# A scatter loop in which VectorE builds its one-hot matrices for two groups at a time

## The chip, the cores and the metric

The kernel runs on one NeuronCore of a Trainium2 chip. The metric is the device time of one execution in microseconds. The core has five engines that matter here: TensorE (PE in the profile, its weight loads PEld), VectorE (DVE), ScalarE (ACT), GpSimd (POOL) and SyncE (SP), which issues the DMAs. Each engine works through its own queue in order and meets the others only at semaphores. What its sequencer does by itself (register arithmetic, waits) is listed with a q, as DVEq.

## The reference

Four graph layers run one after another over 512 nodes with 512 features and 16384 edges. The part that this change touches prepares two 512 x 512 matrices out of the edge list, for the first layer and for the later ones. Cut to that:

```python
# layer 0: edge weights as an attention bias
bias = full((n, n), -1e9); bias[diag, diag] = 0
bias = bias.at[dst, src].set(edge_weight)     # the last edge of a pair wins
scores = q @ k.T / sqrt(64) + bias            # softmax, 8 heads, projection, two layer norms
# layers 1 and 3: segment sums over the edges
sums = segment_sum(beta[dst], src)
neighbor_sum = segment_sum(x[src], dst)
# layer 2: attention masked by adj[src, dst] = 1
```

The edges come sorted by `dst`.

## The kernel before, in words

The edges are cut into 128 tiles of 128, and two tiles make a group: 64 groups (`NG`), four groups (`GI`) to a chunk, 16 chunks (`NI`). Since the edges are sorted by `dst`, a group touches only a window of 32 neighbouring destinations. For each group TensorE multiplies one-hot matrices of the sources with one-hot matrices of the destinations, and so gets two things in one PSUM bank: how many edges each (source, destination) pair has, and the sum of their weights, where an edge that a later one overrides has weight 0. Group q of a chunk always uses bank q, so TensorE can be at most four groups ahead of VectorE (it waits for `group_folded`, L1479).

VectorE brings each result into the bias matrix `W_SD` in two steps. `clear` (L1002) multiplies the window of `W_SD` by "count is zero", so that entries with an edge become zero. `fold` (L1009) adds the weight sums. The windows of neighbouring groups may overlap, so the order is strict: `fold` waits for its own `clear` (`bias_cleared`, L1008), and the next `clear` waits for the `fold` before it (`group_folded`, L1001). Where the window lies is known only when the kernel runs, so the address of each `clear` is worked out in registers, behind that wait. One register word carries the four window starts of a chunk; it is loaded behind the last `clear` of each chunk (`word_of`, L1016).

VectorE also makes the operands of TensorE, two chunks ahead. `dst_part` (L964) compares an iota with the keys of one group and writes a bf16 one-hot, `dst_hot`; the out and in shapes are 128 x 256 bf16. `weight_part` (L971) multiplies that by the edge weights and writes `weight_hot` in f32. For one group VectorE's order is: clear, dst_part, fold, weight_part. The first two chunks get theirs ahead of the loop, with one instruction for a whole chunk (`dst_hots` through L904, `weight_hots`, L958), so 14 chunks make operands inside the loop and the last two don't.

Beside it, TensorE works on score products (`beside`, L1468) and on a quarter of a value product per chunk (`value_pass`, L1492) for the attention that follows. ScalarE copies the counts out of PSUM (`take_counts`, L691), and GpSimd adds them into a count matrix `A_SD` (`add_counts`, L499), four additions per chunk. When the last group is folded, VectorE sets `bias_built`, and TensorE goes on with the transposes of the bias. In code, the loop takes `else` branches when a window is wider than 32; with this input they aren't run.

Of the kernel before, what the change touches and what calls it, by code (L numbers as in the profile page):

```python
# [8 lines left out]
ALU = mybir.AluOpType  # L9
# [3 lines left out]
P = 128  # L13
# [10 lines left out]
GI = 4  # L24
NI = NG // GI
CH = 2 * GI
# [150 lines left out]
def gnn_program(nc, a, out):  # L177

    ctx = ExitStack()
    with ctx:  # L180
        def sb(name, shape, dt=FP32):
            return ctx.enter_context(nc.sbuf_tensor(name, shape, dt))

        def sem(name):
            return ctx.enter_context(nc.semaphore(name))
# [67 lines left out]
        column_key = hf[:, 1472:1536].bitcast(BF16)  # L253
        last_weight = hf[:, 1536:1664]
# [7 lines left out]
        iota_2 = sb("iota_2", [P, P, 2], BF16)  # L262
# [11 lines left out]
        def slots(w):  # L274
            return w.rearrange("p (s q n j) -> p s q n j", s=2, q=GI, j=2)
# [3 lines left out]
        dst_hot = slots(xf[:, 1024:2048].bitcast(BF16))  # L279
        weight_hot = slots(RB[:, :, :].rearrange("p b n -> p (b n)"))  # L280
# [41 lines left out]
        dst_hot_ready = sem("dst_hot_ready")  # L322
        weight_hot_ready = sem("weight_hot_ready")
# [541 lines left out]
        def _(dve):  # L865
# [93 lines left out]
                                  weights.rearrange("p (q n j) -> p q n j", n=1, j=2).broadcast_to([P, GI, P, 2]),  # L959
                                  ALU.mult).then_inc(weight_hot_ready, GI)  # L960

            def dst_part(c, q):
                keys = column_key[:, c * CH + 2 * q:c * CH + 2 * q + 2]
                dve.tensor_tensor(dst_hot[:, c % 2, q, :, :], iota_2[:, :, :],  # L964
                                  keys.rearrange("p (n j) -> p n j", n=1).broadcast_to([P, P, 2]),
                                  ALU.is_equal).then_inc(dst_hot_ready, 1)

            def weight_part(c, q):
                weights = last_weight[:, c * CH + 2 * q:c * CH + 2 * q + 2]
                dve.wait_ge(dst_hot_ready, c * GI + q + 1)  # L970
                dve.tensor_tensor(weight_hot[:, c % 2, q, :, :], dst_hot[:, c % 2, q, :, :],  # L971
                                  weights.rearrange("p (n j) -> p n j", n=1).broadcast_to([P, P, 2]),
                                  ALU.mult).then_inc(weight_hot_ready, 1)

            for c in range(2):
                dst_hots(c, chunk(column_key, c))
# [16 lines left out]
            def window_start(word, q):  # L993
                return dve.snap((((word >> (7 * q)) & 127) * 4).with_bounds(min_val=0, max_val=N - WIN))

            def clear(g, q, base):

                win = W_SD[:, :, bass.ds(base, WIN)]

                dve.wait_ge(count_ready, g + 1)  # L1000
                dve.wait_ge(group_folded, g + GI)  # L1001
                dve.scalar_tensor_tensor(out=win, in0=group_bank[q][:, 0, :, :], scalar=0.0, in1=win,  # L1002
                                         op0=ALU.is_equal, op1=ALU.mult).then_inc(bias_cleared, 1)
                return win

            def fold(g, q, win):

                dve.wait_ge(bias_cleared, g + 1)  # L1008
                dve.tensor_tensor(win, win, group_bank[q][:, 1, :, :], ALU.add).then_inc(group_folded, 1)  # L1009
# [4 lines left out]
            with dve.If(wide < 1):  # L1014
                def word_of(c):
                    return dve.value_load(packed_i[0:1, c:c + 1], min_val=0, max_val=(1 << 28) - 1)  # L1016

                word = word_of(0)
                base = window_start(word, 0)
                for c in range(NI):  # L1020
                    g, more = c * GI, c + 2 < NI
                    for q in range(GI):
                        win = clear(g + q, q, base)
                        if q == GI - 1 and c + 1 < NI:
                            word = word_of(c + 1)
                        if q < GI - 1 or c + 1 < NI:
                            base = window_start(word, (q + 1) % GI)
                        if more:
                            dst_part(c + 2, q)
                        fold(g + q, q, win)  # L1030
                        if more:
                            weight_part(c + 2, q)
            with dve.Else():
                dve.wait_ge(early_ready, BEFORE)
                dve.tensor_copy(dst_rel, dstT).then_inc(rebuild_step, 1)
# [773 lines left out]
```

## Time and profile before

| | |
|---|---|
| time, median of 3 runs | 474.84 us (474.69 to 477.04) |
| the profiled execution, its own time | 475.59 us |
| span of that execution, first to last instruction | 473.6 us |
| mean granted TensorE clock | 0.990 of full speed |
| busy share: PE, DVE, ACT, POOL | 96%, 63%, 43%, 31% |
| scatter loop, first to last VectorE instruction | 58.9 to 135.7 us |

Times inside the trace count from the first instruction of the span. A start and a duration in a row of the timeline are those of one instruction, or of several merged ones with their count. The duration includes a tail in which the next instruction of the engine already runs, so two neighbours can overlap. A mark in brackets tells that the engine sat idle ahead of the instruction, and what ended this.

### The profile page before, as it was taken

To read this page: it belongs to the slowest core of one execution; us is meant where nothing else is said; L and a number is where in the kernel's file an instruction comes from. 1 tells how busy PE (TensorE), PEld (TensorE's weight loads), DVE (VectorE), ACT (ScalarE), POOL (GpSimd) and SP (SyncE) were. 2 spreads that over 40 slices of the span, in tenths; PEclk is the share of its full clock that TensorE was granted. 3 is DMA by queue.
4 is the path that set the end of the run, shared out by engine and by line. 5 is a ranking of instruction groups with operands and counts; after the bars stand their busy time and mean duration, and the time that the engine had idled before them with its cause. 6 is when DMAs were issued, how large, how long until landed. Compare 5 with 4: busy or idle time off the path is not lost.

```text
span 473.6 us, 7088 instructions
## 1 busy us (share of the span) xinstructions
PE 453.5 (96%) x2289; PEld 284.2 (60%) x2289; DVE 300.5 (63%) x639; ACT 202.4 (43%) x394; POOL 146.1 (31%) x159
## 2 busy tenths in 40 slices
PE   6999999999778999999999899999999999999995
PEld 2533366666647999444444688656755887444443
DVE  6779999998869775569404635858896400664116
ACT  5779967876449772222110245424341331012110
POOL 4299444433451007100001635645420450000000
PEclk9999999999899999999999999999999999999998
DMA  7900000000045006175410000001103100000002
GB/s 254 319 1 1 1 3 0 2 1 2 2 144 215 1 2 221 46 264 180 122 34 0 1 0 1 1 0 39 51 2 110 67 1 0 1 0 0 0 1 89
DMA packets 13602, 25.82 MB, mean 55 GB/s; under 512 B 896, under 2 KB 1280, under 8 KB 13568
## 3 DMA queue, kind: packets, MB, share of 16 engines
q1 hardware_dynamic: 13568, 25.38, 15.7%
q8 instruction: 20, 0.33, 0.3%
q14 instruction: 14, 0.11, 0.1%
HBM read 24.33 MB, written 1.05 MB: 54 GB/s over the span
## 4 chain that ended last, share of the span: by engine, by line
PE 85%; DVE 9%; issue 2%; ACT 2%; DVEq 1%; DMA 0%; SPq 0%
PE ring L1344 26%; PE banks L1545 6%; PE ring L1350 5%; PE banks L1485 4%; PE ring L1383 4%; PE ring L1670 3%; PE banks L1652 3%; PE banks L1643 3%; PE banks L1608 3%; PE banks L1686 3%; PE ring L1686 3%; PE ring L1770 3%; PE banks L1596 2%; DVE HH L919 2%; PE ring L1454 2%; PE ring L1492 2%
## 5 line engine op out<-in xcount | busy, mean ns | idle before, releaser
L1344 PE MATMUL ring<-G,WA 128*128 128x512 f32 x160 | 70.2, 593 | 0.5 <-ACT WA L624 0.5
L1344 PEld LDWEIGHTS ring<-G,WA 128*128 128x128 f32 x160 | 29.8, 190 | 35.5 <-issue 34.4
L499 POOL TENSOR_TENSOR A_SD<-A_SD,HH 128x128 f32 x64 | 31.7, 495 | 49.3 <-ACT HH L691 44.0
L1485 PE MATMUL banks<-RB,WB 128*128 128x128 f32 x256 | 44.6, 299 | 0.0
L638 ACT ACTIVATE sd<-mv,eps 128x1 f32<-128x1 f32 x32 | 9.4, 294 | 80.9 <-DVE mv L1121 78.6
L537 POOL TENSOR_TENSOR RB<-X,vec 128x512 f32<-128x512 f32 x8 | 10.0, 1265 | 99.9 <-DVE X L1143 72.6
L624 ACT ACTIVATE WA<-ring 128x512 f32<-128x512 f32 x42 | 24.2, 591 | 32.1 <-PE ring L1350 32.1
L1147 DVE TENSOR_TENSOR HH<-ring,RB 128x512 f32<-128x512 f32 x10 | 6.9, 691 | 47.5 <-PE ring L1344 42.9
L1485 PEld LDWEIGHTS banks<-RB,WB 128*128 128x128 f32 x256 | 36.2, 202 | 0.0
L1289 DVE TENSOR_REDUCE G<-ring 128x256 f32<-128x2048 f32 x8 | 18.3, 2292 | 24.4 <-PE ring L1670 24.4
L919 DVE TENSOR_REDUCE HH<-banks 128x6 f32<-128x768 f32 x32 | 29.2, 953 | 5.1 <-PE banks L1409 4.9
L1545 PE MATMUL banks<-VB,WA 128*128 128x64 f32 x256 | 29.4, 274 | 0.0
L1545 PEld LDWEIGHTS banks<-VB,WA 128*128 128x128 f32 x256 | 29.1, 192 | 0.0
L691 ACT ACTIVATE HH<-banks 128x128 f32<-128x128 f32 x64 | 17.6, 278 | 22.6 <-PE banks L1485 20.6
L971 DVE TENSOR_TENSOR RB<-X,HH 128x256 f32<-128x256 bf16 x56 | 26.3, 470 | 0.0
L583 POOL TENSOR_TENSOR G<-G 128x1024 f32<-128x1024 f32 x7 | 16.4, 2349 | 29.9 <-DVE G L1306 16.8
L727 ACT ACTIVATE G<-G,nmax 128x512 f32<-128x512 f32 x32 | 22.8, 715 | 5.4 <-DVE nmax L1065 5.4
L1065 DVE CUSTOM_DVE_ANT_0 G<-G,WA 128x512 f32<-128x512 f32 x32 | 22.3, 733 | 1.9 <-ACT WA L624 1.8
L964 DVE TENSOR_TENSOR X<-iota,HH 128x256 bf16<-128x256 bf16 x56 | 19.2, 343 | 5.3 <-issue 5.3
L1151 DVE SCALAR_TENSOR_TENSOR HH<-ring,rc,RB 128x512 f32<-128x512 f32 x7 | 5.3, 750 | 27.0 <-PE ring L1770 19.6
L1147 DVE TENSOR_TENSOR RB<-ring,vec 128x512 f32<-128x512 f32 x8 | 5.5, 690 | 26.3 <-PE ring L1344 26.3
L1350 PE MATMUL ring<-ident,G 128*128 128x128 f32 x128 | 17.8, 289 | 3.7 <-ACT G L727 2.4
(216 smaller groups left out, 958.0 us busy)
## 6 DMA issues: line engine op xcount, KB each, us to landing
WA<-in_wqkv SPq DMA_DIRECT2D x2, 1024.0 KB, 9.0
WB<-in_wo SPq DMA_DIRECT2D x2, 1024.0 KB, 8.1
WC<-in_w SPq DMA_DIRECT2D x2, 1024.0 KB, 7.7
G<-in_w SPq DMA_DIRECT2D x1, 2048.0 KB, 12.8
G<-in_w SPq DMA_DIRECT2D x2, 1024.0 KB, 6.8
WA<-in_xT SPq DMA_DIRECT2D x4, 256.0 KB, 4.6
WA<-in_wqkv SPq DMA_DIRECT2D x4, 256.0 KB, 5.5
vec<-in_g SPq DMA_DIRECT2D x4, 256.0 KB, 8.5
```

The costliest lines, as they stand in the source:

```text
L499: pool.tensor_tensor(win, win, cnt_g[:, q, :, :], ALU.add).then_inc(group_added, 1)
L624: ins = act.activation(dst, src, ACT.Copy, scale=scale)
L727: act.activation(probs[:, k, :], probs[:, k, :], ACT.Exp, bias=nmax[:, k:k + 1], scale=-1.0, accum_out=row_sums[:, k:k + 1]).then_inc(exp_ ...
L919: dve.tensor_reduce(later_of[:, 2 * (p % 2):2 * (p % 2) + 2, p // 2, :], bank_all[:, first:first + 2, 0:3 * P].rearrange("p r (c e) -> p r ...
L964: dve.tensor_tensor(dst_hot[:, c % 2, q, :, :], iota_2[:, :, :], keys.rearrange("p (n j) -> p n j", n=1).broadcast_to([P, P, 2]), ALU.is_e ...
L971: dve.tensor_tensor(weight_hot[:, c % 2, q, :, :], dst_hot[:, c % 2, q, :, :], weights.rearrange("p (n j) -> p n j", n=1).broadcast_to([P, ...
L1065: dve.tensor_tensor_reduce(out=probs[:, k, :], in0=probs[:, k, :], in1=B_DS[:, b, :], scale=-1.0, scalar=3.0e38, op0=ALU.add, op1=ALU.min, ...
L1344: last = nc.tensor.matmul(t[:, :], lhs(k), rhs_(k), start=(k == 0), stop=(k == n_k - 1))
L1350: last = nc.tensor.transpose(t[:, k * P:(k + 1) * P], block_of(k), ident[:, :])
L1485: last = nc.tensor.matmul(weights, src_wide[:, slot_, q, :, j], weight_hot[:, slot_, q, :, j], start=False, stop=(j == 1), skip_group_chec ...
L1545: last = nc.tensor.matmul(bank[b][:, g * HD:(g + 1) * HD], probsT[g % 2][:, m, b * P:(b + 1) * P], VB[:, m, g * HD:(g + 1) * HD], start=(m ...
L1686: last = nc.tensor.matmul(t, cols(w1, k, f % NB), XT[:, k, half * UN:(half + 1) * UN], start=(k == 0), stop=(k == NB - 1))
```

## The change

In the branch that runs, `dst_part` and `weight_part` are replaced by `dst_pair` and `weight_pair`, which do two groups in one instruction, and the place of these instructions changes. Before, a `dst_part` stood between each clear and its fold, and a `weight_part` behind the fold. Now each clear is followed by one pair instruction, then comes its fold, and nothing stands between a fold and the next clear. In a chunk c the four places hold:

- group 0: `weight_pair` for groups 2 and 3 of chunk c + 1
- group 1: `dst_pair` for groups 0 and 1 of chunk c + 2
- group 2: `weight_pair` for groups 0 and 1 of chunk c + 2
- group 3: `dst_pair` for groups 2 and 3 of chunk c + 2

```diff
-            def dst_part(c, q):
-                keys = column_key[:, c * CH + 2 * q:c * CH + 2 * q + 2]
-                dve.tensor_tensor(dst_hot[:, c % 2, q, :, :], iota_2[:, :, :],
-                                  keys.rearrange("p (n j) -> p n j", n=1).broadcast_to([P, P, 2]),
-                                  ALU.is_equal).then_inc(dst_hot_ready, 1)
-
-            def weight_part(c, q):
-                weights = last_weight[:, c * CH + 2 * q:c * CH + 2 * q + 2]
-                dve.wait_ge(dst_hot_ready, c * GI + q + 1)
-                dve.tensor_tensor(weight_hot[:, c % 2, q, :, :], dst_hot[:, c % 2, q, :, :],
-                                  weights.rearrange("p (n j) -> p n j", n=1).broadcast_to([P, P, 2]),
-                                  ALU.mult).then_inc(weight_hot_ready, 1)
+            def dst_pair(c, q):
+                keys = column_key[:, c * CH + 2 * q:c * CH + 2 * q + 4]
+                dve.tensor_tensor(dst_hot[:, c % 2, q:q + 2, :, :],
+                                  iota_2[:, :, :].rearrange("p (q n) j -> p q n j", q=1).broadcast_to([P, 2, P, 2]),
+                                  keys.rearrange("p (q n j) -> p q n j", n=1, j=2).broadcast_to([P, 2, P, 2]),
+                                  ALU.is_equal).then_inc(dst_hot_ready, 2)
+
+            def weight_pair(c, q):
+                weights = last_weight[:, c * CH + 2 * q:c * CH + 2 * q + 4]
+                dve.wait_ge(dst_hot_ready, c * GI + q + 2)
+                dve.tensor_tensor(weight_hot[:, c % 2, q:q + 2, :, :], dst_hot[:, c % 2, q:q + 2, :, :],
+                                  weights.rearrange("p (q n j) -> p q n j", n=1, j=2).broadcast_to([P, 2, P, 2]),
+                                  ALU.mult).then_inc(weight_hot_ready, 2)
...
                             base = window_start(word, (q + 1) % GI)
-                        if more:
-                            dst_part(c + 2, q)
+                        if q == 0 and 1 <= c < NI - 1:
+                            weight_pair(c + 1, 2)
+                        if more and q % 2:
+                            dst_pair(c + 2, q - 1)
+                        if more and q == 2:
+                            weight_pair(c + 2, 0)
                         fold(g + q, q, win)
-                        if more:
-                            weight_part(c + 2, q)
```

`more` is true in chunks 0 to 13.

## Rows read from the trace of the kernel before

**Rows 1.** The page: the span, and each engine's busy time and share.

```profile
span 473.6 us, 7088 instructions
PE 453.5 (96%) x2289; PEld 284.2 (60%) x2289; DVE 300.5 (63%) x639; ACT 202.4 (43%) x394; POOL 146.1 (31%) x159
```

**Rows 2.** Chain of waits, 60 to 215 us: start us, us, engine, tile, line.

```profile
73.76 0.22 PE banks L1482 x2
...
78.35 0.22 PE banks L1482 x2
...
105.61 0.29 DVE W_SD L1002
105.90 0.20 DVE X L964
106.10 0.20 DVE W_SD L1009
```

**Rows 3.** Busy us by stretch: PE, PEld, DVE, ACT, POOL, granted PE clock, DMA share, GB/s.

```profile
58.00:95.00 37.00, 36.92 (x241) 24.69 (x240) 33.54 (x119) 27.81 (x63) 16.39 (x32) 1.00 0.01 2
95.00:123.00 28.00, 25.73 (x164) 16.89 (x163) 25.20 (x91) 19.61 (x43) 10.29 (x23) 1.00 0.00 1
123.00:126.40 3.40, 3.19 (x17) 3.09 (x18) 3.35 (x14) 0.55 (x2) 1.39 (x3) 0.50 0.02 5
```

**Rows 4.** VectorE's timeline, two groups inside the loop: start us, us, engine, line, operation.

```profile
100.68 0.29 DVE L1002 SCALAR_TENSOR_TENSOR W_SD<-banks,W_SD 128x128 f32 x1
100.89 0.28 DVE L964 TENSOR_TENSOR X<-iota,HH 128x256 bf16<-128x256 bf16 x1
101.09 0.28 DVE L1009 TENSOR_TENSOR W_SD<-W_SD,banks 128x128 f32 x1
101.28 0.48 DVE L971 TENSOR_TENSOR RB<-X,HH 128x256 f32<-128x256 bf16 x1
101.73 0.29 DVE L1002 SCALAR_TENSOR_TENSOR W_SD<-banks,W_SD 128x128 f32 x1
102.39 0.29 DVE L964 TENSOR_TENSOR X<-iota,HH 128x256 bf16<-128x256 bf16 x1 [0.36 <-issue]
102.59 0.28 DVE L1009 TENSOR_TENSOR W_SD<-W_SD,banks 128x128 f32 x1
102.79 0.42 DVE L971 TENSOR_TENSOR RB<-X,HH 128x256 f32<-128x256 bf16 x1
103.16 0.29 DVE L1002 SCALAR_TENSOR_TENSOR W_SD<-banks,W_SD 128x128 f32 x1
```

**Rows 5.** VectorE's timeline: first clear, that of group 56, and the last groups.

```profile
58.87 0.29 DVE L1002 SCALAR_TENSOR_TENSOR W_SD<-banks,W_SD 128x128 f32 x1 [0.48 <-ACT HH L691]
...
127.99 0.28 DVE L1002 SCALAR_TENSOR_TENSOR W_SD<-banks,W_SD 128x128 f32 x1
...
133.43 0.29 DVE L1009 TENSOR_TENSOR W_SD<-W_SD,banks 128x128 f32 x1
134.08 0.29 DVE L1002 SCALAR_TENSOR_TENSOR W_SD<-banks,W_SD 128x128 f32 x1 [0.36 <-DVE W_SD L1009]
134.40 0.29 DVE L1009 TENSOR_TENSOR W_SD<-W_SD,banks 128x128 f32 x1
135.05 0.29 DVE L1002 SCALAR_TENSOR_TENSOR W_SD<-banks,W_SD 128x128 f32 x1 [0.36 <-DVE W_SD L1009]
```

**Rows 6.** Instructions by line: count, ns min/median/max, first and last start us, forms.

```profile
L964 DVE TENSOR_TENSOR X<-iota,HH x56: 274/291/572, 59.1 to 127.2; 128x256 bf16<-128x256 bf16 x56
L904 DVE TENSOR_TENSOR X<-iota,HH x2: 686/689/692, 19.5 to 20.1; 128x1024 bf16<-128x1024 bf16 x2
L971 DVE TENSOR_TENSOR RB<-X,HH x56: 410/420/655, 59.6 to 127.6; 128x256 f32<-128x256 bf16 x56
L958 DVE TENSOR_TENSOR RB<-X,HH x2: 1218/1222/1225, 56.0 to 57.2; 128x1024 f32<-128x1024 bf16 x2
```

**Rows 7.** Timeline, 99 to 102 us: VectorE and GpSimd side by side.

```profile
99.52 0.46 POOL L499 TENSOR_TENSOR A_SD<-A_SD,HH 128x128 f32 x1 [0.36 <-ACT HH L691]
99.60 0.52 DVE L964 TENSOR_TENSOR X<-iota,HH 128x256 bf16<-128x256 bf16 x1
100.04 0.28 DVE L1009 TENSOR_TENSOR W_SD<-W_SD,banks 128x128 f32 x1
101.85 0.46 POOL L499 TENSOR_TENSOR A_SD<-A_SD,HH 128x128 f32 x1 [0.37 <-ACT HH L691]
```

## The prediction

> **What bounds the kernel now.** I began with the page [rows 1]. TensorE is busy for 96% of the span and VectorE for 63%, but these are means over stages with different limits, so they say nothing about the scatter loop. The chain of waits over the loop says more: up to about 95 us it names TensorE, whose chunks follow each other at 78.35 - 73.76 = 4.59 us, and behind that it names VectorE's clear, dst and fold in turn [rows 2]. Busy time by stretch explains the change of name: in both stretches TensorE and VectorE are busy for about nine tenths or more [rows 3]. They run in lockstep, and the later one is the one to cost.
>
> That one is VectorE. Its first clear starts at 58.87 and the clear of group 56, the first with no operands to make, at 127.99 [rows 5]: 69.12 us for 14 chunks, 4.94 each, against TensorE's 4.59. Its timeline shows what a chunk is made of [rows 4]. In an undisturbed group, clear to dst is 0.21 us, dst to fold 0.20, fold to weight 0.19 and weight to the next clear 0.45: 1.05 in all. In the last group of a chunk the register load stands behind the clear, so clear to dst is 0.66, and the group takes 103.16 - 101.73 = 1.43. A chunk without stalls is therefore 3 x 1.05 + 1.43 = 4.58 us. The other 0.36 per chunk, 5.0 us over the loop, are stalls.
>
> The row to look at is the stretch from a fold to the next clear. With a weight step inside it takes 0.64 (101.09 to 101.73) [rows 4]. At the end of the loop, with nothing inside, it takes 133.43 to 134.08 and 134.40 to 135.05, 0.65 both times, and the mark there says that the clear waited 0.36 for the fold, beyond the fold's own 0.29 [rows 5]. So this stretch is a latency: the fold has to end, the wait to release, the address to be worked out. The weight step, which holds the engine for 0.34 (0.42 less the 0.08 by which neighbours overlap [rows 4]), lies **inside a gap that exists anyway and is free**. From clear to fold the empty latency is 0.32 (134.08 to 134.40 [rows 5]), the filled one 0.41 [rows 4]; the dst step there is nearly free too.
>
> **The change part by part.** *Fewer, longer instructions.* Per chunk four dst and four weight steps become two and two. The price of the added length comes from the forms for a whole chunk [rows 6]. For dst: (0.689 - 0.291) us over 1024 - 256 elements is 0.52 ns per element, so 256 more cost 0.13 us. For weight: (1.222 - 0.420) over the same 768 is 1.04 ns, so 256 more cost 0.27. A dst_pair holds the engine for 0.20 + 0.13 = 0.33, a weight_pair for 0.34 + 0.27 = 0.61. VectorE's busy sum does fall: one fixed part is saved per pair.
>
> *Their place.* All four now stand between a clear and its fold, and nothing stands between a fold and the next clear. That gap stays at 0.64, or 0.57 at the end of a chunk (102.59 to 103.16 [rows 4]): it was never set by the weight step, and taking the step out gives back nothing (0.65 when empty [rows 5]). Clear to fold becomes:
> - group 0, weight_pair: 0.21 + 0.61 = 0.82, before 0.41, so +0.41
> - group 1, dst_pair: 0.21 + 0.33 = 0.54, so +0.13
> - group 2, weight_pair: +0.41
> - group 3, dst_pair behind the register load: 0.66 + 0.33 = 0.99, before 0.86, so +0.13
>
> A chunk grows by 1.08 us to 5.66, and 14 chunks by 15.1. At the edges, chunk 0 has no weight_pair in its group 0 (it loses the 0.41 and falls to the empty 0.32, in all -0.50), and chunk 14 has one (0.82 for 0.32, +0.50). They cancel.
>
> *The moved wait.* weight_pair waits for a dst_pair issued one group or more earlier, with a fold and a clear between them, so it should find the count reached: nothing. Behind it on the queue are its fold and the next clear; if it waited, both would be late. The weights of groups 2 and 3 come a whole place later than before, in the next chunk, but still two folds ahead of the fold (group 2 of chunk c) that lets TensorE start the group which reads them. TensorE's own 4.59 fits into 5.66, so nothing waits for operands. ScalarE's counts and GpSimd's additions follow TensorE and have the same slack. No DMA is moved.
>
> *Stalls.* In a row at 99.60 a dst step that started 0.08 after an addition of GpSimd took 0.52 instead of 0.28, and the next fold came only at 100.04, just behind the addition's end at 99.98 [rows 7]. The page "SBUF — State Buffer" of the Trainium skill (section "SBUF: two separate sides") calls the port pair of VectorE and GpSimd an exclusive lock, held for the whole instruction; this row agrees. Where will the additions fall? The addition four groups on started 101.85 - 100.04 = 1.81 after a fold [rows 7]. Counted from the clear of group 0, the new folds stand at 0.82, 2.00, 3.46 and 5.09, and the additions at 2.63, 3.81, 5.27 and (a chunk of 5.66 earlier) 1.24, each for 0.46. The pair steps start at 0.21, 1.67, 2.85 and 4.76. The one at 2.85 meets an addition and waits until 3.09, 0.24; the one at 1.67 waits until 1.70. That is 0.27 per chunk, or a little more where TensorE's other products delay a group, against 0.36 measured before. I take the stalls as **unchanged at 5.0 us**, with the bounds none (-5.0) and twice as much (+5.0).
>
> *The sum.* +15.1 us. The profiled execution would go from 475.59 to 490.7, its span from 473.6 to 488.7; the 2.0 us around the span stay. The median of the runs shown is 474.84, 0.75 below the profiled one, and gives 489.9. I say **490**.
>
> **The rivals.**
>
> *A, faster: the fixed cost per instruction is what counts.* If the gap from fold to clear closed to the engine's pitch of 0.19 once the weight step is gone, a chunk would be 0.82 + 0.54 + 0.82 + 0.99 + 4 x 0.19 = 3.93, below TensorE's 4.59, and TensorE would bind: 14 x (4.59 - 4.94) = -4.9, so 469.9 us. It decides for this side as soon as the gap falls under 0.64 - 1.08/4 = 0.37. For it: the busy sum falls. Against it: the gap was 0.65 when empty [rows 5], because the address arithmetic and the wait stand behind the fold and aren't touched. The page "VectorE: DVE Perf Modes" of the Trainium skill speaks for this side. Its section on the TRN2 errata says that each instruction exposes a fixed latency and advises at least 512 elements, and its section on the DRAIN says that a semaphore adds no cost there. By its 58 cycles at 0.96 GHz, 56 instructions fewer would be an estimated 3.4 us less, 471.4. The trace agrees that there is a fixed part, but the 0.65 of an empty gap shows that the wait here is dearer than the pitch. Chance 0.04.
>
> *B, no change.* The pair steps' added 15.1 us would have to be hidden, for example by a fold that starts before the pair step has released the engine. Nothing in the timeline shows VectorE taking instructions out of order. 474.8 us, chance 0.03.
>
> *C, the dst_pair loses its rate.* With one index more in its operands it could run at the weight step's 1.04 ns per element: 512 x 0.52 ns = 0.27 more, 28 times, +7.5, so 497.4. Against it: the whole-chunk form has the same four indices and shows 0.52 ns [rows 6]. Chance 0.04.
>
> *D, TensorE falls behind at half clock.* In one stretch of the loop, 123.0 to 126.4 us, the granted clock was 0.50, the 1.2 GHz level, and 1.00 before it [rows 3]. With chunks of 5.7 us and more, TensorE idles longer between groups. At the lower level its 4.59 per chunk would be 9.2, above VectorE's 6.0 with stalls, and each such chunk would cost up to 3.2 us, less the lead of four groups. Two such chunks give about 495, at most 496.3. Against it: in the one stretch seen, VectorE was busy for 3.35 of 3.40 us, so nothing was lost. Chance 0.05.
>
> **How the numbers follow.** The forecast, with its stalls anywhere between the bounds, has 0.84. It spans 489.9 - 5.0 to 489.9 + 5.0, that is 484.9 to 494.9. For 8 in 10 I take 484 to 497: it holds the forecast and D, and nearly reaches C; A and B, 0.07 together, are left out. What a measurement of this kernel can tell from no change is about 0.5%, or 2.4 us. Faster by more: A, 0.04. Within it: B, 0.03. Slower by more: the rest, 0.93.
>
> **What would show it.** In the profile of the changed kernel, 28 weight_pairs of about 0.69 us and 28 dst_pairs of about 0.42; clear to fold 0.82 and 0.54 by turns, fold to clear still 0.64 to 0.65 with nothing inside and a mark for the wait; a chunk of 5.7 to 6.3 us; the chain on VectorE from early in the loop; VectorE's busy share of the loop lower although the loop is longer. The prediction is wrong if the gap between fold and clear shrinks, if the fold doesn't wait for the pair step, or if the stalls move by more than 5 us.

## The result, and the profile after

The changed kernel takes 488.53 us (median of 4 runs, 487.51 to 489.18) against 475.28 for the kernel before in the same comparison: a ratio of 1.0271, with a 95% interval from 1.0237 to 1.0304. It is 13.2 us slower. The forecast was 490, range 484 to 497.

The page of the changed kernel has the span 12.8 us longer and VectorE's busy time 5.5 us shorter, with 56 instructions fewer on that engine (583 against 639), than in [rows 1]:

```profile
span 486.4 us, 7060 instructions
PE 456.4 (94%) x2289; PEld 284.9 (59%) x2289; DVE 295.0 (61%) x583; ACT 203.3 (42%) x394; POOL 144.3 (30%) x159
```

So an engine with less to do became the reason for a longer run. VectorE's timeline shows how. Here is one whole chunk of the changed kernel (clear is L1003, weight_pair L972, dst_pair L964, fold L1010); it answers to [rows 4]:

```profile
93.42 0.29 DVE L1003 SCALAR_TENSOR_TENSOR W_SD<-banks,W_SD 128x128 f32 x1 [0.28 <-DVE W_SD L1010]
93.63 0.68 DVE L972 TENSOR_TENSOR RB<-X,HH 128x512 f32<-128x512 bf16 x1
94.23 0.28 DVE L1010 TENSOR_TENSOR W_SD<-W_SD,banks 128x128 f32 x1
94.87 0.29 DVE L1003 SCALAR_TENSOR_TENSOR W_SD<-banks,W_SD 128x128 f32 x1 [0.36 <-DVE W_SD L1010]
95.08 0.41 DVE L964 TENSOR_TENSOR X<-iota,HH 128x512 bf16<-128x512 bf16 x1
95.41 0.28 DVE L1010 TENSOR_TENSOR W_SD<-W_SD,banks 128x128 f32 x1
96.05 0.29 DVE L1003 SCALAR_TENSOR_TENSOR W_SD<-banks,W_SD 128x128 f32 x1 [0.36 <-ACT HH L691]
96.52 0.69 DVE L972 TENSOR_TENSOR RB<-X,HH 128x512 f32<-128x512 bf16 x1 [0.17 <-issue]
97.12 0.28 DVE L1010 TENSOR_TENSOR W_SD<-W_SD,banks 128x128 f32 x1
97.77 0.29 DVE L1003 SCALAR_TENSOR_TENSOR W_SD<-banks,W_SD 128x128 f32 x1 [0.36 <-DVE W_SD L1010]
98.42 0.42 DVE L964 TENSOR_TENSOR X<-iota,HH 128x512 bf16<-128x512 bf16 x1 [0.36 <-issue]
98.76 0.28 DVE L1010 TENSOR_TENSOR W_SD<-W_SD,banks 128x128 f32 x1
99.33 0.29 DVE L1003 SCALAR_TENSOR_TENSOR W_SD<-banks,W_SD 128x128 f32 x1 [0.28 <-DVE W_SD L1010]
```

Read the starts. Clear to fold is 0.81 with a weight_pair (93.42 to 94.23), 0.54 with a dst_pair, and 0.99 with the register load and a dst_pair (97.77 to 98.76). Fold to clear is still 0.64, 0.64, 0.65 and, at the chunk's end, 0.57, though nothing stands there any more and VectorE is marked idle for 0.28 to 0.36 of it. The clear at 96.05 is marked as released by ScalarE's count (L691), but its gap is the same 0.64 as those marked for the fold.

What fills this idle time is in the chain of waits of the same kernel, about the clear at 94.87 (start us, us, engine and line; "issue" is time in which the engine waited for nothing that the profile shows):

```profile
94.31 0.21 DVE W_SD L1010
...
94.54 0.02 DVEq L1002
...
94.61 0.04 DVEq L1003
...
94.69 0.04 DVEq L1003
...
94.76 0.06 DVEq L1003
...
94.87 0.29 DVE W_SD L1003
```

The fold ends at 94.52. Only then does the sequencer get past its wait (L1002, at 94.54), and only then does it begin, at 94.61, three register operations for the address of the clear. They end at 94.82. Of the gap, counted from the fold's start at 94.23, the fold itself is 0.29, the release of the wait 0.09, the address 0.26 with the step to the clear.

The loop, from the first clear to that of group 56, answers to [rows 5]:

```profile
58.39 0.29 DVE L1003 SCALAR_TENSOR_TENSOR W_SD<-banks,W_SD 128x128 f32 x1 [0.48 <-ACT HH L691]
...
140.23 0.29 DVE L1003 SCALAR_TENSOR_TENSOR W_SD<-banks,W_SD 128x128 f32 x1 [0.28 <-DVE W_SD L1010]
```

It is 81.84 us, 5.85 per chunk, against 69.12 before: +12.7. The span grew by 12.8. The two differences outside this stretch cancel: the first clear starts 0.48 earlier than before, and chunk 14, which in the changed kernel alone still has a weight_pair, takes 0.54 more from its first clear to its fold (0.85 against 0.31).

### The profile page after: what moved, and what is told of

Its sections match the earlier page's. It is cut to its first block, busy times and chain, and to the rows that moved or that the text cites. A ratio compares the mean times of both kernels' runs of the same rounds, so it can differ in the third digit from the quotient of the medians.

```text
span 486.4 us, 7060 instructions
## 1 busy us (share of the span) xinstructions
PE 456.4 (94%) x2289; PEld 284.9 (59%) x2289; DVE 295.0 (61%) x583; ACT 203.3 (42%) x394; POOL 144.3 (30%) x159
## 4 chain that ended last, share of the span: by engine, by line
PE 77%; DVE 14%; issue 4%; DVEq 2%; ACT 2%; DMA 1%; SPq 0%
PE ring L1347 26%; PE banks L1548 6%; PE ring L1353 5%; DVE RB L972 4%; PE ring L1386 4%; PE ring L1673 3%; PE banks L1655 3%; PE banks L1646 3%; PE banks L1611 3%; PE banks L1689 3%; PE ring L1689 3%; PE ring L1773 3%; PE banks L1599 2%; DVE HH L919 2%; DVE W_SD L1010 2%
## 5 line engine op out<-in xcount | busy, mean ns | idle before, releaser
L499 POOL TENSOR_TENSOR A_SD<-A_SD,HH 128x128 f32 x64 | 29.8, 466 | 64.4 <-ACT HH L691 61.6
L1488 PE MATMUL banks<-RB,WB 128*128 128x128 f32 x256 | 45.9, 303 | 0.0
L691 ACT ACTIVATE HH<-banks 128x128 f32<-128x128 f32 x64 | 17.7, 278 | 34.9 <-PE banks L1488 32.2
L1003 DVE SCALAR_TENSOR_TENSOR W_SD<-banks,W_SD 128x128 f32 x64 | 18.7, 292 | 22.4 <-DVE W_SD L1010 15.3
L972 DVE TENSOR_TENSOR RB<-X,HH 128x512 f32<-128x512 bf16 x28 | 20.8, 744 | 0.6 <-issue 0.6
## 6 DMA issues: line engine op xcount, KB each, us to landing
G<-in_w SPq DMA_DIRECT2D x1, 2048.0 KB, 12.8
```

What stands on the lines that cost most here:

```text
L499: pool.tensor_tensor(win, win, cnt_g[:, q, :, :], ALU.add).then_inc(group_added, 1)
L972: dve.tensor_tensor(weight_hot[:, c % 2, q:q + 2, :, :], dst_hot[:, c % 2, q:q + 2, :, :], weights.rearrange("p (q n j) -> p q n j", n=1, ...
L1488: last = nc.tensor.matmul(weights, src_wide[:, slot_, q, :, j], weight_hot[:, slot_, q, :, j], start=False, stop=(j == 1), skip_group_chec ...
```

## The experiments

Each kernel was timed in turn with the kernel before on one chip, and its ratio is to those runs, whose median lay between 475.35 and 476.09 us. The theory, called place, says that the gap behind a fold is a latency that hides a short step for free, and that the change moved work out of it. The main rival, called length, says that the longer pair instructions cost wherever they stand.

**Pairs kept, weight_pair moved back behind the fold.**

```diff
-                        if q == 0 and 1 <= c < NI - 1:
-                            weight_pair(c + 1, 2)
                         if more and q % 2:
                             dst_pair(c + 2, q - 1)
-                        if more and q == 2:
-                            weight_pair(c + 2, 0)
                         fold(g + q, q, win)
+                        if q == 0 and 1 <= c < NI - 1:
+                            weight_pair(c + 1, 2)
+                        if more and q == 2:
+                            weight_pair(c + 2, 0)
```

> The changed kernel, with each weight_pair moved from between clear and fold to behind the fold; number and length of all instructions stay. Theory (place): the gap from fold to clear is a latency of 0.64 us that can hold a step for nothing up to its length. A weight_pair there takes 0.20 + 0.60 = 0.80 from fold to clear, 0.16 more than the empty gap, and its clear to fold falls from 0.81 to 0.32. A chunk goes from 5.66 to 5.00 us without stalls, 14 chunks save 9.2 us: 479 us, and 481 if the stalls return to those of before. Rival (length): the longer pair instructions cost the same wherever they stand, because they hold VectorE or its operands come later to TensorE: 487 to 489 us.

Measured: 477.88 us, ratio 1.0044 (1.0029 to 1.0058). Same instructions as in the change, another place, and 10.7 us of the 13.2 are gone. That is 1.1 us better than the lower of the two times expected. In part this is the last group of a chunk, whose clear to fold is 0.84 or 0.85 in 13 of 14 chunks (77.50 to 78.35 in one) and not the 0.99 that the expected 5.00 per chunk contains; why is not shown. Its timeline shows the step inside the gap, with 0.81 from fold to clear:

```profile
74.32 0.29 DVE L1010 TENSOR_TENSOR W_SD<-W_SD,banks 128x128 f32 x1
74.53 0.69 DVE L972 TENSOR_TENSOR RB<-X,HH 128x512 f32<-128x512 bf16 x1
75.13 0.28 DVE L1003 SCALAR_TENSOR_TENSOR W_SD<-banks,W_SD 128x128 f32 x1
```

Length is out as the main cause. The weight_pair is too long for the gap by 0.17 us, and the dst_pair still stands on the path; the two hold this kernel 2.3 us above the one before.

**Place alone: single steps, both between clear and fold.**

```diff
-                        if more:
-                            dst_part(c + 2, q)
-                        fold(g + q, q, win)
-                        if more:
-                            weight_part(c + 2, q)
+                        if q == 0 and 1 <= c < NI - 1:
+                            weight_part(c + 1, GI - 1)
+                        if more and q:
+                            weight_part(c + 2, q - 1)
+                        if more:
+                            dst_part(c + 2, q)
+                        fold(g + q, q, win)
```

> The kernel before, one group per instruction as it was, but the weight step of the group before it stands between clear and fold, ahead of the dst step; nothing stands behind the fold. Theory (place): clear to fold becomes 0.21 + 0.34 + 0.20 = 0.75 us instead of 0.41, fold to clear stays at 0.64, 56 groups cost 19 us: 492 to 495 us, slower than the change itself, since the fixed part of four more instructions per chunk is now paid on the path. Rival (length): without pairs there is nothing to pay, 474 to 477 us.

Measured: 491.48 us, ratio 1.0329 (1.0312 to 1.0346), half a microsecond below the expected range. This is the slowest kernel of all, with not one pair in it:

```profile
78.61 0.29 DVE L1002 SCALAR_TENSOR_TENSOR W_SD<-banks,W_SD 128x128 f32 x1 [0.36 <-DVE W_SD L1009]
78.82 0.42 DVE L971 TENSOR_TENSOR RB<-X,HH 128x256 f32<-128x256 bf16 x1
79.15 0.29 DVE L964 TENSOR_TENSOR X<-iota,HH 128x256 bf16<-128x256 bf16 x1
79.36 0.28 DVE L1009 TENSOR_TENSOR W_SD<-W_SD,banks 128x128 f32 x1
80.00 0.29 DVE L1002 SCALAR_TENSOR_TENSOR W_SD<-banks,W_SD 128x128 f32 x1 [0.36 <-DVE W_SD L1009]
```

Clear to fold is 0.75, fold to clear 0.64, as worked out. It also splits the change into its two halves: place alone costs 491.48 - 475.59 = 15.9 us, and pairing, at that place, gives back the difference of the ratios, 1.0329 - 1.0271, or 2.8 us. That the expected 19 us were not reached is told with the stalls below.

**Pairs for dst alone, weights single and behind the folds.**

```diff
-                        if more:
-                            dst_part(c + 2, q)
-                        fold(g + q, q, win)
-                        if more:
-                            weight_part(c + 2, q)
+                        if more and q % 2:
+                            dst_pair(c + 2, q - 1)
+                        fold(g + q, q, win)
+                        if q == 0 and 1 <= c < NI - 1:
+                            weight_part(c + 1, GI - 1)
+                        if more and q:
+                            weight_part(c + 2, q - 1)
```

> The kernel before with the dst steps alone in pairs, between clear and fold of groups 1 and 3; the weight steps stay one per group and behind a fold. Theory (place): clear to fold is 0.32 in groups 0 and 2 and 0.54 and 0.99 in groups 1 and 3, against 0.41, 0.41, 0.41 and 0.86 before; a chunk is 4.68 us against 4.58, 14 chunks cost 1.4 us: 475 to 478 us. Rival (length): half of the pairs, and so about half of the 13 us of the change, 480 to 483 us.

Measured: 475.37 us, ratio 0.9995 (0.9984 to 1.0006): no change that can be measured. Half of the edit is harmless, and it is the half that leaves the weight step where it was.

**The change with the address worked out ahead of the wait.** The wait for the fold stood ahead of the register operations of the address. Here it is put on the clear itself (this holds for the branch that runs; in the other one the wait stays where it was):

```diff
                 dve.wait_ge(count_ready, g + 1)
-                dve.wait_ge(group_folded, g + GI)
-                dve.scalar_tensor_tensor(out=win, ...).then_inc(bias_cleared, 1)
+                step = dve.scalar_tensor_tensor(out=win, ...).then_inc(bias_cleared, 1)
+                step.wait_op(group_folded, g + GI, "sem-ge")
```

> The changed kernel, with the wait for the fold put on the clear itself, so that the address of the clear is worked out ahead of that wait. Theory (place; the gap is register arithmetic that begins only when the fold has ended): fold to clear falls from 0.64 to about the 0.32 of the empty stretch from clear to fold, a chunk from 5.66 to 4.5 us without stalls, and TensorE's 4.59 with some stalls sets the pace: 472 to 476 us, all of the loss gone although every pair step stays where it is. Rival (semaphore): the gap is the time a wait takes to be released, 0.6 us or more remain, 486 to 489 us.

Measured: 469.90 us, ratio 0.9879 (0.9862 to 0.9895), 2 us better than expected. All the pair steps stay where the change put them, and the kernel is now faster than the one before:

```profile
118.12 0.68 DVE L972 TENSOR_TENSOR RB<-X,HH 128x512 f32<-128x512 bf16 x1
118.72 0.28 DVE L1014 TENSOR_TENSOR W_SD<-W_SD,banks 128x128 f32 x1
119.03 0.29 DVE L1005 SCALAR_TENSOR_TENSOR W_SD<-banks,W_SD 128x128 f32 x1
```

Fold to clear is 0.31, half of what it was. This shows that the gap was for one half the separate wait and the register arithmetic queued behind it, and that this gap is what the change ran into.

**The kernel before with the same early address.** The same edit, made to the kernel before.

> The kernel before, with the wait for the fold put on the clear itself, as in the changed kernel with the early address. Theory (place): fold to clear is now set by the weight step, 0.20 + 0.34 = 0.54 us instead of 0.64, a chunk of VectorE is 4.25 us without stalls, below TensorE's 4.59; TensorE sets the pace, and the time is that of the changed kernel with the early address, 469 to 472 us. So with the gap closed, it no longer matters how the steps are placed. Rival (length): the short steps keep an advantage over the pairs, and this kernel comes out some us below 469.

Measured: 469.62 us, ratio 0.9866 (0.9845 to 0.9886): the lowest median found, though its interval overlaps those of three other kernels here, and it beats both kernels by one moved wait. The change makes no measurable difference once the gap is halved (469.90 against 469.62). TensorE's busy time is a first hint why. These are the rows for 60 to 95 us of the changed kernel, and then of this one (PE, PEld, DVE, ACT, POOL, granted PE clock, DMA share, GB/s):

```profile
60.00:95.00 35.00, 30.96 (x194) 19.90 (x193) 24.09 (x72) 23.13 (x51) 11.85 (x26) 1.00 0.01 1
```

```profile
60.00:95.00 35.00, 35.00 (x233) 23.95 (x231) 31.82 (x123) 26.74 (x60) 16.95 (x30) 1.00 0.01 2
```

TensorE is without a gap here, while in the changed kernel it idled for 4.0 of 35 us. But the kernel before is nearly as full in such a stretch (36.92 of 37.00 us in [rows 3]), so the busy share does not tell where the 6 us to that kernel come from. The length of the loop does:

```profile
58.41 0.29 DVE L1004 SCALAR_TENSOR_TENSOR W_SD<-banks,W_SD 128x128 f32 x1 [0.48 <-ACT HH L691]
...
122.91 0.29 DVE L1004 SCALAR_TENSOR_TENSOR W_SD<-banks,W_SD 128x128 f32 x1
```

That is 64.50 us, 4.61 per chunk, against 4.94 before. The changed kernel with the early address has 4.60 (57.89 to 122.32), and the next two kernels below have 4.60 and 4.58, though VectorE has a different amount of work in each. All four lie at the 4.59 that the prediction read for TensorE's chunk. That TensorE sets this pace is concluded from that agreement; no run shortens TensorE's chunk.

**Gaps filled by the theory alone.** No wait is moved; the dst steps of a chunk become one instruction ahead of the register load, and the weights stay behind the folds.

```diff
+                        if more and q == GI - 1:
+                            dst_chunk(c + 2)
                         if q == GI - 1 and c + 1 < NI:
                             word = word_of(c + 1)
...
                         fold(g + q, q, win)
-                        if more:
-                            weight_part(c + 2, q)
+                        if 1 <= c < NI - 1 and q < GI - 1:
+                            weight_part(c + 1, q + 1)
+                        if more and q == GI - 1:
+                            weight_part(c + 2, 0)
```

> The kernel before, arranged by the theory alone: the weight steps stay one per group behind a fold, and the dst steps of a whole chunk become one instruction, placed behind the last clear of the chunk and ahead of the register load, whose time covers most of it; the other clears have nothing between them and their fold. Theory (place): groups take 0.32 + 0.64 = 0.96 us three times and 0.82 + 0.57 = 1.39 once, a chunk 4.27 instead of 4.58, and with stalls as before 4.6, which is TensorE's pace too: 470.5 to 473 us, faster than the kernel before. Rival (length): longer instructions cost as in the change, and a step of 1024 elements makes it slower than before, 478 us or more.

Measured: 470.96 us, ratio 0.9899 (0.9848 to 0.9949). An instruction with twice the elements of a pair stands in a kernel that is faster than the one before, because the register load covers it. The last clear of a chunk reaches its fold after 0.80 us, where the kernel before needed 0.86 with a quarter of the work in it:

```profile
85.81 0.29 DVE L1005 SCALAR_TENSOR_TENSOR W_SD<-banks,W_SD 128x128 f32 x1
86.02 0.68 DVE L904 TENSOR_TENSOR X<-iota,HH 128x1024 bf16<-128x1024 bf16 x1
86.61 0.28 DVE L1012 TENSOR_TENSOR W_SD<-W_SD,banks 128x128 f32 x1
```

**Both together.** The filled gaps and the early address in one kernel; the edits are those above.

> The kernel with the filled gaps (dst steps of a chunk in one instruction ahead of the register load, weight steps behind the folds), with the wait for the fold on the clear itself as well. Theory (place, with TensorE's pace below it): VectorE's chunk falls from 4.27 to about 3.95 us without stalls, but TensorE's 4.59 has set the pace already, so 469 to 470.5 us, the same as the two kernels with the early address. Rival: VectorE still sets the pace in these kernels, and the 0.3 us per chunk come off: 466 us or less.

Measured: 470.53 us, ratio 0.9903 (0.9880 to 0.9927), at the upper end of what was expected. Less work on VectorE's path brings nothing more in this loop; the next step would be to shorten TensorE's chunk, which was not tried.

**Additions of GpSimd cut short, in the changed kernel and in the one before.**

```diff
-                pool.tensor_tensor(win, win, cnt_g[:, q, :, :], ALU.add).then_inc(group_added, 1)
+                pool.tensor_tensor(win[:, :, 0:1], win[:, :, 0:1], cnt_g[:, q, :, 0:1], ALU.add).then_inc(group_added, 1)
...
-            pool.memset(A_SD[:, :, :], 0.0).then_inc(zeroed, 1)
+            pool.memset(A_SD[:, :, :], 1.0).then_inc(zeroed, 1)
```

> The changed kernel, with GpSimd's additions of the counts cut to one column of the 32 of each window, into a count matrix that starts at one, so most counts are left out. Theory (port): the pair steps no longer wait for additions; their mean length of 0.744 us falls to 0.68, and with the dst_pairs some 2 us go: 486 to 487.5 us. Rival (other stalls): what lies above the sum of the undisturbed steps isn't from GpSimd, and the time stays within 1 us of 488.5.

> The kernel before, with the same cut of GpSimd's additions to one column (most counts left out). Theory (port): 56 dst steps lose 0.058 us each over their undisturbed 0.285, 3.2 us, all on the path; of the weight steps' 0.053 each a part lies in the gap behind the fold; 3 to 4 us go: 471 to 473 us. So the change loses 15 us without additions and 13 with them, because it has fewer steps that can be stopped. Rival (other stalls): within 1 us of 475.5.

Measured: 486.62 us, ratio 1.0219 (1.0202 to 1.0236), for the changed kernel so cut, and 472.12, ratio 0.9912 (0.9896 to 0.9929), for the one before. The groups by line show what became shorter (busy us, mean ns of one, idle before). The weight_pairs of the changed kernel, whole and then cut:

```profile
L972 DVE TENSOR_TENSOR RB<-X,HH 128x512 f32<-128x512 bf16 x28 | 20.8, 744 | 0.6 <-issue 0.6
```

```profile
L972 DVE TENSOR_TENSOR RB<-X,HH 128x512 f32<-128x512 bf16 x28 | 19.2, 684 | 0.6 <-issue 0.6
```

The kernel before, whole and then cut:

```profile
L971 DVE TENSOR_TENSOR RB<-X,HH 128x256 f32<-128x256 bf16 x56 | 26.3, 470 | 0.0
L964 DVE TENSOR_TENSOR X<-iota,HH 128x256 bf16<-128x256 bf16 x56 | 19.2, 343 | 5.3 <-issue 5.3
```

```profile
L971 DVE TENSOR_TENSOR RB<-X,HH 128x256 f32<-128x256 bf16 x56 | 23.6, 421 | 0.0
L964 DVE TENSOR_TENSOR X<-iota,HH 128x256 bf16<-128x256 bf16 x56 | 16.0, 285 | 5.5 <-issue 5.5
```

The part of GpSimd's additions that is left out cost the kernel before 476.09 - 472.12 = 4.0 us and the changed one 488.53 - 486.62 = 1.9 (over two comparisons). Without it the change costs 486.62 - 472.12 = 14.5 us, near the 15.1 that the prediction had without any change of the stalls. That the changed kernel loses less because it has fewer steps, as expected above, is not borne out; see the stalls below.

## Why the prediction was right, and where it was off

**The gap behind the fold (0.64, "gives back nothing").** Right, and shown: 0.64 to 0.65 when empty in the changed kernel, 0.31 once the address is worked out earlier. The first view that carried this was the end of the loop before [rows 5].

**The price of the added length.** Right. The forecast had clear to fold at 0.82, 0.54 and 0.99; measured are 0.81, 0.54 and 0.99. The section on the TRN2 errata of "VectorE: DVE Perf Modes" in the Trainium skill prices an instruction at 58 cycles and its elements at 0.96 GHz. For 512 elements at one per cycle that is an estimated 0.594 us; the trace agrees when it is read as the distance of two starts (93.63 to 94.23, 0.60).

**The stalls ("unchanged at 5.0 us").** This is the step that was off, by its size. The loop without stalls was forecast at 14 x 5.66 - 0.50 = 78.74 us, the missing first step of chunk 0 taken off, and measured are 81.84: 3.1 us of stalls, not 5.0. The profiled execution was forecast at 490.7 and took 488.38. Of these 2.3 us about 1.9 are the stalls, and the rest is the loop's earlier start (0.48), which the working did not have. The working itself had 0.27 per chunk, 3.8 us; the 5.0 was carried over from the kernel before. It had the weight_pair of group 2 meet an addition in every chunk. It did so for 0.15 us or more in 5 of 14. One of them (L499 is the addition):

```profile
90.30 0.46 POOL L499 TENSOR_TENSOR A_SD<-A_SD,HH 128x128 f32 x1 [1.04 <-ACT HH L691]
90.42 0.89 DVE L972 TENSOR_TENSOR RB<-X,HH 128x512 f32<-128x512 bf16 x1
91.22 0.27 DVE L1010 TENSOR_TENSOR W_SD<-W_SD,banks 128x128 f32 x1
```

The weight_pair started 0.12 behind the addition and took 0.89 instead of 0.68. The runs with short additions show the mechanism by its price: the steps are back at 684, 421 and 285 ns. "SBUF — State Buffer" of the Trainium skill (section "SBUF: two separate sides") calls the port pair that VectorE and GpSimd share an exclusive lock; these runs agree. With short additions the changed loop takes 79.79 us (58.56 to 138.35), so about 2.0 of its 3.1 us of stalls are the additions'; another 0.8 are three late weight_pairs, told at the end.

The number of steps does not decide the stalls. The kernel with place alone has 56 dst and 56 weight steps, as many as the kernel before, and yet few stalls: its loop of 84.88 us (58.80 to 143.68) is 2.1 above 14 of its undisturbed chunks (5.93 each, as from 77.23 to 83.16, less 0.21 for chunk 0). Its dst steps average 295 ns instead of 343; where the steps stand in time against the additions is the likely reason, which no run varies alone. So it missed its 19 us by stalls that fell from 5.0 to 2.1, and pairing at that place saves its 2.8 us by its fixed parts and not by fewer stalls.

**The moved wait of weight_pair, TensorE's slack, no DMA.** Apart from the three late weight_pairs at the end of this text, nothing in the trace speaks against them.

**Rival A, the fixed cost per instruction.** It had the threshold at a gap of 0.37 us, and 469.9 us below it. The early address brought the gap to 0.31 and the time to 469.90. So the rival named the right condition, and the change didn't meet it. That the time agrees to the tenth is luck; what agrees for a reason is TensorE's 4.59 per chunk below the threshold. The section on the DRAIN in "VectorE: DVE Perf Modes" of the Trainium skill says that a semaphore adds no cost there, for copies in a row. For the short steps here the runs differ, and they decide: a step behind a wait on the step just before it starts 0.31 after it (118.72 to 119.03), and one with no such wait 0.21 after it (clear to dst, [rows 4]).

**Rival C** fell: a dst_pair takes 0.41 to 0.42 us undisturbed, as forecast. **Rival D**: its half clock came about, its price did not. The granted clock of the changed kernel was at the 1.2 GHz level for longer than before:

```profile
133.20:136.70 3.50, 2.92 (x15) 2.34 (x13) 2.79 (x8) 0.56 (x2) 0.91 (x2) 0.50 0.02 5
136.70:140.00 3.30, 2.72 (x14) 2.05 (x12) 2.15 (x7) 1.78 (x4) 1.38 (x2) 0.61 0.00 0
```

VectorE's gaps from fold to clear in this stretch stayed at 0.63 to 0.64 us, 0.57 at a chunk's end, so TensorE never made it wait longer.

## What to carry to other kernels

In this kernel, a wait between two dependent steps of one engine left a gap, and what stood in the gap was free up to its length: before steps are merged or moved, look for a place where the same gap is already empty, and measure it. A fall of the busy sum was no gain here, as the engine was bound by such gaps. And look at what the gap is made of: here half of it was a separate wait and register arithmetic queued behind it without need. Moving one wait was worth 1.3%, without touching a step; the best arrangement of the steps came to 1.0%, with an interval that reaches as far.

## What the runs showed of the hardware that was not expected

The pitch of a clear behind a fold, 0.64 us, could be halved by where the wait stands: with the wait on the clear itself instead of ahead of its register operations, the same two steps start 0.31 apart.

Three weight_pairs of the changed kernel start 0.26 to 0.29 us later behind their clear than the others, with nothing that the profile shows to wait for (a row with that mark stands in the chunk above, at 96.52). They lie 23.3 us, four chunks, apart; these are the other two in the chain of waits:

```profile
73.25 0.69 DVE RB L972
...
119.78 0.69 DVE RB L972
```

They cost 0.8 us in all. They are not GpSimd's: with short additions the same three pairs are late, by as much (here the third):

```profile
118.13 0.29 DVE L1003 SCALAR_TENSOR_TENSOR W_SD<-banks,W_SD 128x128 f32 x1 [0.36 <-ACT HH L691]
118.59 0.69 DVE L972 TENSOR_TENSOR RB<-X,HH 128x512 f32<-128x512 bf16 x1 [0.17 <-issue]
```

In the chain, the record of the pair's own wait (L971) stands right ahead of each, although the dst_pair it waits for had ended half a microsecond before the clear. Whether the wait is the reason is not shown; the cause stays open.
